# Second pass of a two-pass convolution block: groups of chunks, lag of the loads, and a wider add

## The diff under test

`TRIPS` goes from eight groups of one or two chunks to six of two or three: in each image three, two and two. `TRIP_LAG` goes from 2 to 1: a group is reloaded after the store of the next group has been issued, not the one after that. All of PSUM becomes one tensor, so that the two tiles of a row lie side by side, and `add_formed` adds both to x with one instruction of 128 x 896 in place of two of 128 x 448. The semaphore `added` counts rows and not tiles; the waits on it are for whole rows.

```diff
--- before.py
+++ after.py
@@ -18,8 +18,8 @@
 W_MAX = 1024.0
 SPILLED = (5, 6, 12, 13)
 KEPT = ((1, 2), (1, 2))
-TRIPS = ((0, 1), (5, 6), (2, 3), (4,), (7,), (8, 9), (12, 13), (10, 11))
-TRIP_LAG = 2
+TRIPS = ((0, 1, 2), (5, 6), (3, 4), (7, 8, 9), (12, 13), (10, 11))
+TRIP_LAG = 1
 RELU_AT = (((0, 0), (0, 1)), ((0, 2), (0, 3)), ((1, 0), (1, 1)), ((1, 2), (1, 3)), ((2, 0), (2, 1)), ((2, 2), (2, 3)),
            ((3, 0),), ((3, 1), (3, 2)), ((3, 3),), ())
 ADD_AT = {2: 0, 4: 1, 6: 2, 9: 3}
@@ -63,7 +63,7 @@
     assert CT == 4 and FORMED[:2] == [0, 1] and len(RELU_AT) == NF
     TRIP_OF = {l: trip for trip, ls in enumerate(TRIPS) for l in ls}
     RESULTS = [(len(TRIPS) - 1, -1)] + [(trip, 0) for trip in range(len(TRIPS) - 1)]
-    assert sorted(TRIP_OF) == list(range(U)) and TRIPS[-1] == tuple(FORMED[-2:])
+    assert sorted(TRIP_OF) == list(range(U)) and set(FORMED[-2:]) <= set(TRIPS[-1])
     assert all(ls[0] // NCH == ls[-1] // NCH for ls in TRIPS)
 
     pairs = "(j h) (t p) s -> j h p t s"
@@ -148,11 +148,12 @@
         b_t = sb("b_t", [P, CT])
         bn_a = sb("bn_a", [P, CT])
         bn_b = sb("bn_b", [P, CT])
-        grams = [ctx.enter_context(nc.psum_tensor(f"g_ps{i}", [P, 512], F32)) for i in range(3)]
-        banks = [ctx.enter_context(nc.psum_tensor(f"y_ps{i}", [P, 512], F32)) for i in range(CT)]
-        stat_ps = ctx.enter_context(nc.psum_tensor("stat_ps", [P, 512], F32))
-
-        banks2 = [grams[1], banks[0], grams[2], banks[1], grams[0], banks[2], stat_ps, banks[3]]
+        ps_all = ctx.enter_context(nc.psum_tensor("ps_all", [P, NBANK2, 512], F32))
+
+        banks2 = [ps_all[:, i, :] for i in range(NBANK2)]
+        grams = [banks2[4], banks2[0], banks2[2]]
+        banks = [banks2[1], banks2[3], banks2[5], banks2[7]]
+        stat_ps = banks2[6]
         V_BANK = [0, 1, 2, 0]
         V_BEFORE = [(2, 3), (4, 1)]
 
@@ -364,7 +365,7 @@
                     if l in SPILLED:
                         sp.wait_ge(added_spill, NSP * j + SPILLED.index(l) + 1)
                     else:
-                        sp.wait_ge(added, CT * (NF * (j + offset) + FORMED.index(l) + 1))
+                        sp.wait_ge(added, CH * (NF * (j + offset) + FORMED.index(l) + 1))
                 there, here = trip(out_v, j + offset, k)
                 sp.dma_start(there, here).then_inc(out_done[k], 16)
 
@@ -683,17 +684,17 @@
             def seed2(j, r, row, early):
 
                 if not early:
-                    dve.wait_ge(added, CT * (NF * j + r - 2) + 2 * row + 2)
+                    dve.wait_ge(added, CH * (NF * j + r - 2) + row + 1)
                 dve.wait_ge(both2_done, CH * (NF * j + r) + row + 1)
                 v.tensor_copy(bank2(NF * j + r, 2 * row + 1)[:, 0:N], bank2(NF * j + r, 2 * row)[:, 0:N]).then_inc(seeded2, 1)
 
             def add_formed(j, r, row):
 
-                l = FORMED[r]
-                for place in range(2 * row, 2 * row + 2):
-                    xk = xbuf[:, l // NCH, ORDER[place], cols(l % NCH)]
-                    dve.wait_ge(relu_ready, CT * (NF * j + r) + place + 1)
-                    v.tensor_tensor(xk, bank2(NF * j + r, place)[:, 0:N], xk, ALU.add).then_inc(added, 1)
+                l, n = FORMED[r], NF * j + r
+                at = (CT * n + 2 * row) % NBANK2
+                xk = xbuf[:, l // NCH, row::CH, cols(l % NCH)]
+                dve.wait_ge(relu_ready, CT * n + 2 * row + 2)
+                v.tensor_tensor(xk, ps_all[:, at:at + 2, 0:N], xk, ALU.add).then_inc(added, 1)
 
             def add_spilled(j, l):
 
@@ -1077,7 +1078,7 @@
                 if row == 0:
                     pe.wait_ge(sum_lo2_ready, n + 1)
                 if not (first and r < 2):
-                    pe.wait_ge(added, CT * (n - 2) + 2 * row + 1)
+                    pe.wait_ge(added, CH * (n - 2) + row + 1)
                 else:
                     pe.wait_ge(v_used, V_BEFORE[r][row])
                 form_half(bank2(NF * j + r, 2 * row)[:, 0:N], split[:, (NF * j + r) % SPLITS], "both", row).then_inc(both2_done, 1)
```

## The computation

```python
idx = arange(512)[None, :] + arange(512)[:, None]
W = conv[:, 0, 0][idx]                        # 512 x 512, from 1023 values
y = einsum("bchw,oc->bohw", group_norm(x, 32 groups), W)
y = (y - mean(y, (0, 2, 3))) * rsqrt(var(y, (0, 2, 3)) + eps) * gamma + beta
out = x + relu(y)
```

## The kernel as it stood

| what | value |
|---|---|
| median of 3 executions | 2717.36 us (2717.2 to 2717.87) |
| profiled execution, its own time | 2717.03 us |
| its span in the profile | 2715.1 us |
| PE, VectorE (DVE), ScalarE (ACT), GpSimd (POOL) busy | 2518.3, 2402.6, 2221.5, 1632.9 us |
| read from and written to device memory | 470.81 MB, 264.24 MB |
| granted TensorE clock, mean | 0.99 |

### Its profile

One profiled execution on the slowest core, in us unless ns is written; L12 is line 12 of the kernel. 1 busy time (PEld: TensorE's weight loads), 2 busy tenths in 40 slices (PEclk: granted clock), 3 DMA queues, 4 the chain that ended last, 5 costly groups with the idle time before them and its releaser, 6 DMA issues.

```text
span 2715.1 us, 41236 instructions
## 1 busy us (share of the span) xinstructions
PE 2518.3 (93%) x13892; PEld 1360.1 (50%) x13892; DVE 2402.6 (88%) x4151; ACT 2221.5 (82%) x2722; POOL 1632.9 (60%) x740
## 2 busy tenths in 40 slices
PE   1999999999999999999998988899989988999888
PEld 0555555555555555555554444444444444444444
DVE  7898988989889898898957989999999999999897
ACT  4777777777777777778755999999999999999997
POOL 3666666676666767666653555555555555555554
PEclk9999999999999999999998999999999999999999
DMA  8999999999999999999992999999999999999997
GB/s 282 260 279 281 280 280 279 273 281 279 282 276 273 281 280 281 279 281 272 280 255 112 348 375 372 383 389 373 369 374 388 372 372 398 378 368 370 370 380 276
DMA packets 705696, 853.95 MB, mean 315 GB/s; under 512 B 472752, under 2 KB 560944, under 8 KB 705584
## 3 DMA queue, kind: packets, MB, share of 16 engines
q1 hardware_dynamic: 705584, 852.55, 96.2%
HBM read 470.81 MB, written 264.24 MB: 271 GB/s over the span
## 4 chain that ended last, share of the span: by engine, by line
PE 59%; ACT 18%; DMA 9%; DVE 5%; issue 5%; POOL 3%; SPq 1%; ACTq 0%; DVEq 0%
PE g_ps L1039 25%; PE y_ps L1025 9%; PE y_ps L1027 9%; PE y_ps L1026 9%; DMA xbuf<-x 9%; ACT arena L934 6%; ACT arena L915 4%; POOL arena L803 3%; ACT y_sb L950 2%; ACT y_ps L941 2%; DVE xbuf L704 2%; ACT g_ps L941 1%; ACT arena L929 1%; DVE arena L680 1%; PE g_ps L1025 1%
## 5 line engine op out<-in xcount | busy, mean ns | idle before, releaser
L1039 PE MATMUL g_ps<-arena 128*128 128x256 f16 (+2 forms) x4480 | 761.7, 321 | 0.6 <-DMA arena<-arena 0.6
L803 POOL TENSOR_TENSOR arena<-arena 128x896 f16<-128x896 f32 x160 | 410.3, 2564 | 545.9 <-DVE arena L680 545.9
L763 POOL TENSOR_TENSOR arena<-xbuf,arena 128x896 f16<-128x896 f32 x224 | 534.6, 2399 | 338.9 <-ACT arena L842 207.7
L1039 PEld LDWEIGHTS g_ps<-arena 128*128 128x128 f16 x4480 | 438.3, 98 | 323.3 <-issue 2.2
L827 ACT ACTIVATE xbuf<-xbuf,coef 128x448 f32<-128x448 f32 (+1 forms) x640 | 529.8, 899 | 0.0
L1025 PE MATMUL y_ps<-arena,d_hi 128*128 128x448 f16 x1408 | 502.2, 357 | 0.0
L1026 PE MATMUL y_ps<-arena,d_hi 128*128 128x448 f16 x1408 | 501.9, 356 | 0.0
L1027 PE MATMUL y_ps<-arena,d_lo 128*128 128x448 f16 x1408 | 501.7, 356 | 0.0
L418 DVE BATCH_NORM_STATS2 x_stats<-xbuf 128x6 f32<-128x448 f32 x896 | 488.2, 609 | 9.3 <-DMA xbuf<-x 9.2
L463 DVE TENSOR_TENSOR arena<-xbuf,arena 128x896 f16<-128x896 f32 (+1 forms) x160 | 317.8, 1986 | 63.9 <-DMA arena<-arena 58.4
L842 ACT CAST arena<-xbuf 128x1792 f16<-128x1792 f32 (+1 forms) x160 | 364.7, 2279 | 0.1
(11 more groups left out here) (123 smaller groups left out, 4609.2 us busy)
## 6 DMA issues: line engine op xcount, KB each, us to landing
xbuf<-x SPq DMA_DIRECT2D x154, 1792.0 KB, 12.7
out<-xbuf SPq DMA_DIRECT2D x96, 1792.0 KB, 10.1
xbuf<-x SPq DMA_DIRECT2D x140, 896.0 KB, 6.4
y_scratch<-y_sb SPq DMA_DIRECT2D x64, 896.0 KB, 5.9
y_sb<-y_scratch SPq DMA_DIRECT2D x32, 896.0 KB, 12.2
arena<-y_scratch SPq DMA_DIRECT2D x32, 896.0 KB, 13.8
out<-xbuf SPq DMA_DIRECT2D x32, 896.0 KB, 12.5
arena<-arena SPq DMA_TRANSPOSE x128, 9.6
```

The lines of the kernel that those rows point to most:

```text
L763: last = p.tensor_tensor(at[:, 1, ct:ct + step], xbuf[:, h, ct:ct + step, unit_cols(u)], at[:, 0, ct:ct + step], ALU.subtract)
L803: p.tensor_tensor(split[:, (NF * j + r) % SPLITS, 1, CH:CT], g2[:, (NF * j + r) % 2, CH:], split[:, (NF * j + r) % SPLITS, 0, CH:CT], ALU. ...
L1039: return t.matmul(out, left, right, start=start, stop=False, skip_group_check=True)
```

## Forecast, written ahead of the run

ScalarE was taken as the fullest engine, with DMA transfers flooring a pair at about 75.9 us. The add's and load's gains (up to 2.4 and 2.6 us) were limited to about 1.8 us a pair, 29 us: 2688 us, range 2664 to 2722.

## On the chip

The edit hardly moved the run time (+0.22%).

| | before | after |
|---|---|---|
| median, 20 executions each | 2717.42 us (2713.65 to 2719.94) | 2723.14 us (2719.16 to 2730.08) |
| profiled execution: own time, span | 2717.03, 2715.1 us | 2722.71, 2720.9 us |

The ratio is 1.0022, with a 95% interval of 1.0015 to 1.0029: slower by 0.2%, where 1% faster was forecast. Every ratio here is of executions in the fast state; one of the four of the kernel before with fewer bytes took 3482.71 us in a slower one and is left out. The first pass did not move: the batch coefficients are done at 1459.7 us in the trace of before and 1459.6 in that of after. The last operation on a spilled chunk begins 3.7 us later (2698.27 us against 2694.61), and from there to the end of the span it takes 22.6 us against 20.5.

A forecast was written before the change was run, and what follows sets the result against it.

The forecast's parts named there:

- What bounds the second pass: Second pass, 78.2 us a pair: ScalarE fullest, busy 72.9 us, idle some 5.2, half for a load, half for GpSimd.
- The wide add: Second pass, VectorE: 616 ns narrow, 1092 ns wide, so 0.14 us less a row, 2.8 us a pair over 20 rows.
- the step that let the saving come back through ScalarE's wait for GpSimd: Second pass: VectorE is not the limit, so its saving pays only through this wait, 2.4 us a pair at most.
- The load of chunks 10 and 11: Second pass: with only a larger store, 0.9 MB less, ahead of it, ScalarE's 2.6 us wait should mostly go.
- strongest way to the other side: Second pass: loads wait for their group's store, land later; 1.5 us more a pair, 2741 us; slower by over 0.2%: 0.18.
- The floor by transfers: Second pass: 29.4 MB a pair at 377 GB/s, DMA 97% busy, allow about 75.9 us unless larger pieces go faster.
- The sum: Second pass: not 5 but about 1.8 us a pair gained, to 76.4 us; 16 x 1.8 = 29 us in all.

## Afterwards

### Why the prediction missed: the loads of the groups of three came too late

The main cause of the measured outcome is the groups of three. With the new groups and lag but the narrow adds the kernel took 2724.8 us, 0.23% over the kernel before, so the 0.22% of the whole change is theirs; the wide add alone gave 2717.16 us, a ratio of 1.0001. The step of the prediction that failed is that it followed one load, that of chunks 10 and 11, and let no wait arise at the larger groups' own loads. And the two halves of the regrouping pull against each other: the lag of 1 with the old groups took 2690.05 us, 1% faster, and the groups of three give all of that back and a little more.

What bounds the second pass. The prediction took ScalarE as the fullest engine, with some 5.2 us a pair of waiting in two halves, one for a load and one for GpSimd. That held. With the lag of 1 alone, or with 9% of the bytes left out (three quarters of the loads of spilled chunks), ScalarE no longer waited for a load, and the kernel took 2690 or 2692 us. Of the 39.6 us of waiting for loads some 12 came back as waiting for GpSimd, which grew from 36.8 us to 48.9 and 48.8. A pair took 76.1 us in both, at a busy share of the DMA engines of 0.98 in the one and 0.91 in the other, so there the engines hold the pace and not the transfers.

The wide add. The prediction gave it 2.8 us of VectorE a pair, from the mean durations of single operations (2 x 616 against 1092 ns). This term was mis-sized: in the traces, back to back, narrow adds start 0.53 us apart, each overlapping the end of the one before, and the wide one holds its place for 1.00 us. The row is 0.06 us shorter there, 1.2 us a pair, and the engine's busy time fell by 1.7 us a pair. The Trainium skill, in "Vector Engine (DVE) Microarchitecture Reference", section 5.2, has about 75 ns as the cost of an instruction after overlap, which for 20 fewer gives an estimate of 1.5 us a pair; the trace agrees, with 1.2 and 1.7 us on either side of it. The larger failure is the step that let the saving come back through ScalarE's wait for GpSimd. With the wide add alone that wait was 35.6 us against 36.8. The saving turned into waiting in front of the add itself, 82.1 us for relus against 29.2 in the kernel before, since the first half of a row can no longer be added while the second relu runs. That run had the old groups and lag, whose load was still waited for; the wide add was not run where that wait was gone.

The load of chunks 10 and 11. The prediction said that its wait of 2.6 us a pair should mostly go, as less stands ahead of it. The single long wait did go. The step that failed was to follow this load only and to stop there: the waits for loads came to 36.4 us again against 39.6, in 35 pieces and not 14, and in the chain of work that ended last they are, but for three at the load of chunks 3 and 4, at the loads of the groups of three. There these form a closed loop, in 22 of 28 half pairs. The group is stored after the add to its third chunk, the store lands after 9.3 us, its own load lands 21.8 us later, ScalarE can then normalise the first chunk of that group, and in that same round VectorE adds to the last chunk of the other image's group of three, whose store is next. With 7.8 us of work that makes 38.8 us, twice a pair, against 78.3 us a pair measured. The larger group enters three times: its store waits a round longer for the third chunk, and store and load are each larger. That the three shares add up in this way was read from the trace and not taken apart by a run. Nor was the share of TensorE's clock, whose granted mean from 1500 to 2650 us was 0.97 against 0.99 before. The prediction had loads that wait for their own group's store and land later as its strongest way to the other side, at 1.5 us a pair; it came at 0.2 (3.7 us over some 15 pairs), plus 2.1 us at the end of the kernel, where chunks 7 to 9 are stored in one piece: from the last spilled add to the end took 22.6 us against 20.5, with and without the wide add.

The floor by transfers. The prediction read "97% busy" as a floor of 75.9 us a pair and let that limit the gain. No run went below it, but it is not what stopped them. With the lag of 1 alone a pair took 76.1 us, close to the 76.4 forecast; with 9% fewer bytes, where this floor would lie lower, it took 76.1 us as well. So the forecast limit came near for another reason than its own. And a share below 1 does not mean that loads land in time: the kernel after, with 9% fewer bytes and the DMA engines at 0.90, still waited 17.4 us for loads and stood 13.2 us behind the kernel before with the same cut. The Trainium skill, in "DMA: Bandwidth & Descriptors", section "Bandwidth", advises batching transfers to a mebibyte and more. Here the smallest piece was 0.9 MB already; 23% fewer packets (105,914 against 138,315 from 1500 us on) left the rate where it was, 375 GB/s in both kernels from 1500 to 2650 us. The same page of the Trainium skill, in "Anatomy of one DMA — SWDGE (gpsimd) path", says that any wait for a semaphore happens on the issuing sequencer before dispatch. The trace agrees: the queue issues nothing from the end of the spilled loads at 1849.5 us until the store has landed at 1851.5.

The sum. It was 29 us of gain. The lag of 1 alone gave 26 us, as the wait for the load that the prediction named went; the groups of three, which had no term in the sum, cost some 33 us (1.0023 against 0.9901 of 2717 us), and the add gave none.

### What to carry to other kernels

When a buffer is reloaded in place, write down the loop for each group: last use, store, its landing, the load behind whatever was issued between, first use, and the work back to the next store; a larger group lengthens nearly all of these, and more bytes per transfer pay nothing if the rate does not rise. Change lag and group size apart, for their effects had opposite signs here. Cost an instruction on a full engine by the distance between starts and not by its mean duration, and before merging two, see whether the second half of the input comes later than the first.

### What the runs showed of the hardware

In single stretches the busy share of the DMA engines says little on how much they move. In two stretches of 3.9 us of the kernel after the share is 1.00 at 341 GB/s and 1.04 at 428:

```profile
core 0: us, PE busy (x) PEld busy (x) DVE busy (x) ACT busy (x) POOL busy (x), PEclk, DMA share, GB/s
1854.00:1857.90 3.90, 3.90 (x22) 2.00 (x21) 2.55 (x5) 3.90 (x7) 3.44 (x2) 1.00 1.00 341
1857.90:1861.80 3.90, 3.90 (x21) 1.86 (x19) 3.87 (x6) 3.90 (x6) 0.49 (x2) 1.00 1.04 428
```

What sets the one or the other, reads against writes or the kind of piece, was not tried. Over many pairs the two go together: 350 GB/s at 0.91, 377 at 0.97, 386 at 0.98 and, with the groups of three and the lag of 2, 282 at 0.72 are each 385 to 394 GB/s for a share of 1.

TensorE's granted clock was lower where it waited more. With the groups of three and the lag of 2 the engine was busy for 752.71 us of 1039 and the granted clock was 0.87 in that stretch; with the old groups and the lag of 1 it was busy for 948.86 us and had 0.99.

```profile
1606.00:2645.00 1039.00, 752.71 (x3597) 365.82 (x3595) 715.88 (x1037) 730.41 (x980) 425.71 (x200) 0.87 0.72 282
```

In the kernel after (0.97 from 1500 to 2650 us, before 0.99) a stretch in which it was busy for 1.72 of 3.9 us was followed by one at 0.62, between the two levels of 1.2 and 2.4 GHz:

```profile
1877.40:1881.30 3.90, 1.72 (x9) 0.69 (x8) 3.90 (x5) 3.63 (x7) 3.67 (x2) 0.94 0.73 296
1881.30:1885.20 3.90, 3.90 (x15) 1.66 (x14) 3.87 (x6) 3.90 (x5) 1.78 (x1) 0.62 0.84 330
```
